# Value products of the second layer: one group of four heads per slot, or two groups of two

## The diff under test

`values` now takes a half. At the end of a slot the products of the first two heads of `ORDER = (1, 0, 3, 2)`, heads 1 and 0, are issued when two exponentials of the slot are done. Those of heads 3 and 2 are issued in the next slot, behind its third key-score product. Only the second half counts up `pv_done`. The last slot's second half stands ahead of the last batch's work. Products, tiles and their number stay the same.

```diff
-            def values(u, s):
+            def values(u, s, half):
                 k = u % NBUF
-                wait(exp_done, 4 * (u * QB + s) + 4)
-                if s == 0 and u:
+                wait(exp_done, 4 * (u * QB + s) + 2 * half + 2)
+                if s == 0 and u and not half:
                     wait(evac, u)
-                for j in range(4):
+                for j in ORDER[2 * half:2 * half + 2]:
                     last = mm(pv[32 * j:32 * j + VW, :], vb[k][:, s, :], pt[:, s % 2, j, :], start=(s == 0), stop=(s == QB - 1))
-                last.then_inc(pv_done, 1)
+                if half:
+                    last.then_inc(pv_done, 1)
...
             def last_batch(b):
 
+                values(U - 1, QB - 1, 1)
                 turn_out(U - 1)
...
                     key_scores(g, 2)
+                    if g:
+                        values((g - 1) // QB, (g - 1) % QB, 1)
                     if ahead:
                         max_scores(n + 1)
                     key_scores(g, 3)
...
                     key_scores(g + 1, 1)
-                    values(u, s)
+                    values(u, s, 0)
```

## What the kernel has to compute

```python
def _L1_attn_ref(x, Wq, Wk, Wv, memory, memory_norm, memory_weight):
    D_MODEL = 256; N_QUERY = 4; N_HEAD = 8; D_HEAD = 8      # x: (8, 512, 256)
    q = x @ Wq.T; k = x @ Wk.T; v = x @ Wv.T
    qh = q.reshape(b, s, N_QUERY, N_HEAD, D_HEAD)
    kh = k.reshape(b, s, N_HEAD, D_HEAD)
    vh = v.reshape(b, s, N_HEAD, D_HEAD)
    scores = jnp.einsum('bsqhd,bthd->bqhst', qh, kh) * scale
    probs = jax.nn.softmax(scores, axis=-1)
    a_dot = jnp.einsum('bqhst,bthd->bsqhd', probs, vh)
    ...
```

## Baseline

| | before |
|---|---|
| time, median of 3 runs | 2685.17 us (2678.53 to 2685.98) |
| the profiled execution's own time | 2676.04 us |
| its span | 2674.3 us |
| TensorE (PE) busy | 1981.5 us, 74% |
| VectorE (DVE) busy | 1805.5 us, 68% |
| ScalarE (ACT) busy | 1283.4 us, 48% |
| GpSimd (POOL) busy | 1219.9 us, 46% |
| mean granted TensorE clock | 0.876 |

### One profiled run, no edit

One profiled execution on the slowest core, in us unless ns is written; L12 is line 12 of the kernel. 1 busy time (PEld: TensorE's weight loads), 2 busy tenths in 40 slices (PEclk: granted clock), 3 DMA queues, 4 the chain that ended last, 5 costly groups with the idle time before them and its releaser, 6 DMA issues. The chain is left out here.

```text
span 2674.3 us, 41645 instructions
## 1 busy us (share of the span) xinstructions
PE 1981.5 (74%) x12156; PEld 982.0 (37%) x12157; DVE 1805.5 (68%) x4129; ACT 1283.4 (48%) x2820; POOL 1219.9 (46%) x1501
## 2 busy tenths in 40 slices
PE   4577887788786488888267887888888878885690
PEld 1243444444443277777112222222222222223460
DVE  3345767777768344444477988788888886875374
ACT  1244454445442155555136766666666657572130
POOL 1213556555646500000544556657575735245582
PEclk7788898998887699999569989898989889897795
DMA  4445554553228588776423232323232312133367
GB/s 107 132 138 166 186 181 160 169 165 113 91 68 239 146 256 250 236 240 214 124 84 89 73 81 79 100 66 87 63 88 62 86 30 61 54 90 104 73 98 203
DMA packets 337804, 338.00 MB, mean 126 GB/s; under 512 B 92908, under 2 KB 300899, under 8 KB 337626
## 3 DMA queue, kind: packets, MB, share of 16 engines
q1 hardware_dynamic: 282154, 223.58, 28.1%
q0 software_dynamic: 43520, 107.56, 14.4%
q10 hardware_dynamic: 11952, 4.71, 0.6%
HBM read 172.41 MB, written 178.31 MB: 131 GB/s over the span
## 5 line engine op out<-in xcount | busy, mean ns | idle before, releaser
L2038 DVE TENSOR_REDUCE negmax_l<-side_l 128x1 f32<-128x512 f32 x1024 | 672.3, 682 | 177.1 <-PE side_l L2380 170.0
L2002 ACT ACTIVATE we<-st_l 128x512 f32<-128x512 f32 x1024 | 547.4, 595 | 268.6 <-PE st_l L2392 263.6
L2380 PE MATMUL side_l<-we 48*128 48x512 bf16 x1024 | 355.2, 413 | 74.9 <-DVE negmax_l L2038 61.0
L790 DVE TENSOR_REDUCE negmax_l<-side_l 128x1 f32<-128x384 f32 (+3 forms) x512 | 241.3, 483 | 191.8 <-PE side_l L1118 187.9
L2392 PE MATMUL st_l<-we 51*128 51x512 bf16 x1024 | 345.2, 408 | 26.4 <-ACT we L2002 15.6
L749 ACT ACTIVATE wall<-st_l 128x256 f32<-128x256 f32 (+3 forms) x512 | 200.0, 435 | 247.2 <-PE st_l L1131 241.4
L2400 PE MATMUL pv_l<-we 128*32 128x512 f32 x2048 | 294.4, 649 | 1.5 <-ACT we L2002 0.4
L559 POOL DMA_INDIRECT xs_d<-hb_l,gidx x192 | 195.8, 1020 | 74.2 <-issue 56.2
L1117 PE MATMUL side_l<-wall 96*128 96x384 bf16 (+3 forms) x512 | 168.6, 332 | 82.0 <-DVE negmax_l L790 60.1
L2380 PEld LDWEIGHTS side_l<-we 48*128 48x128 bf16 x1024 | 74.0, 95 | 402.3 <-DVE negmax_l L2038 284.8
L1384 DVE COPY xT_e<-ps_x_e 128x512 f32<-128x512 f32 x128 | 82.6, 686 | 190.5 <-PE ps_x_e L1341 190.5
(11 more groups left out here) (421 smaller groups left out, 3906.9 us busy)
## 6 DMA issues: line engine op xcount, KB each, us to landing
xs_d<-zrow_l POOLq DMA_DIRECT2D x32, 1024.0 KB
xin_e<-xs_d SPq DMA_DIRECT2D x64, 512.0 KB, 5.0
ys_d<-y_e SPq DMA_DIRECT2D x64, 512.0 KB, 3.1
wall<-q_stack SPq DMA_DIRECT2D x32, 384.0 KB
we<-q_stack SPq DMA_DIRECT2D x128, 96.0 KB
acc_d<-fill_e POOLq DMA_DIRECT2D x18, 512.0 KB, 5.4
wall<-in_L_ffn_w_experts SPq DMA_DIRECT2D x8, 1024.0 KB, 9.8
wall<-in_L_ffn_w_experts SPq DMA_DIRECT2D x16, 512.0 KB, 7.4
```

The source lines that it names most:

```text
L790: V.tensor_reduce(negmax[:, u % 2, j, s:s + 1], side[:, n % 3, 0:(s + 1) * P], axis=AX.X, op=ALU.max, negate=True).then_inc(items, 1)
L2002: act(pt[:, s % 2, ORDER[o], :], st[:, (g * 4 + o) % 3, :], ACT.Exp, scale=scale).then_inc(exp_done, 1)
L2038: V.tensor_reduce(negmax[:, u % 2, max_col(j), s:s + 1], side[:, n % 3, :], axis=AX.X, op=ALU.max, negate=True).then_inc(items, 1)
L2380: mm(side[:, n % 3, :], qs[k][r:r + RD, h, s * P:(s + 1) * P], ks[k][r:r + RD, :], start=True, stop=True).then_inc(mx_done, 1)
```

## Measured

Slower: a run takes 3.7% more time than it did.

| | before | after |
|---|---|---|
| time, median | 2685.57 us (2678.53 to 2702.13, 4 runs) | 2785.83 us (2783.89 to 2791.43, 4 runs) |
| the profiled execution's own time | 2676.04 us | 2791.43 us |
| its span | 2674.3 us | 2789.6 us |
| TensorE busy | 1981.5 us, 74% | 2192.0 us, 79% |
| VectorE busy | 1805.5 us, 68% | 1819.2 us, 65% |

The kernel became slower: the ratio is 1.037, with a 95% interval of 1.0334 to 1.0406. The medians lie 100.3 us apart.

What follows compares the result with a forecast made beforehand. TensorE (81.9 of 100 us busy) and VectorE (83.5) were both taken as nearly full. A loop longer by 128 us, less some 8 us for earlier-ending waits, gave 2685 + 120 = 2805 us, range 2740 to 2875 us.

Steps and rivals of the forecast that it cites:

- The main cause: In each loop slot's value products, four heads run side by side in two passes; two heads would still need both.
- The bound: In the loop's 256 slots, TensorE (81.9 of 100 us busy) and VectorE (83.5) have little to spare.
- The cost of a second group: On TensorE, a half costs about 0.85 us like the whole, adding 256 x 0.85 = 218 us.
- What idle time takes up: TensorE's uneven idle time, 0.74 us a slot, hides 0.35 of the 0.85 us; 0.5 us a slot lengthens the loop.
- The waits that were to end earlier: Value products wait 32.0 us in all for ScalarE's exponential; at most 32 us back, some 8 us taken off.
- The other side: Loop: extra pass fits into TensorE's idle time, smoother scores cut VectorE's idle 20 us: 2665 us; chance of faster 0.07.

## Looking back

### Why the prediction was right, and where a term was off

**The main cause.** The change cuts the group of four value products that each of the loop's 256 slots had in two, with score products between the halves. The four heads write four different blocks of 32 output partitions. Each product shows in the trace as two instructions of 0.62 us; the first ones of all heads run side by side, then the second ones, in two passes. So the group of four heads takes 1.06 us, and a group of two takes 1.05 us. The same products kept TensorE busy 294.4 us before and 555.5 us after. With the halves put back side by side the kernel took 2680.39 us against 2677.46 us of the kernel before on the same chip; with the halves at the old place and a whole pair of score products between them it took 2802.01 us against 2682.43 us. The split, not the place, makes the loss. The prediction said so and forecast 2805 us; 2785.83 us was measured.

The Trainium skill, "TensorE: Matmul & The Clock Gate", Part 3 on packing small matmuls, states that products with outputs in different blocks of 32 partitions run concurrently, and that a pack lasts as long as one product plus about 4 ns for each further one. The traces agree nearly: 1.04, 1.05 and 1.06 us for one, two and four heads.

**The bound.** The prediction said that neither TensorE (81.9 of 100 us busy in a stretch) nor VectorE (83.5) had much to spare. For TensorE that held: over the whole loop of 256 slots it went from 82.6% busy to 93.2%. VectorE fell from 81.9% to 74.6%; it did the same work and waited longer for max-score products, 256.4 us instead of 170.0 over the execution.

**The cost of a second group.** The prediction put it at 0.85 us a slot, 218 us in all: two passes of 0.43 us, and nothing for getting into the group and out of it. TensorE's busy time in the loop rose by 213.6 us, which is close, but that agreement is luck. From the start of a group of two to the start of the product behind it the trace shows 0.99 us (1701.69 to 1702.68), and a pair of score products ahead of a group takes 0.31 us where a pair ahead of another pair takes 0.22 us; the medians over the loop are 0.99, 0.31 and 0.23 us. So the second group takes about 1.08 us of the array's time. The busy time grew by less, as it counts the tails of products (a score product is shown as 0.39 us though the next pair can start 0.22 us after it), and as the clock rose.

**What idle time takes up.** The prediction let 0.35 us of a slot hide, by judgement and not from a row. Of the 1.08 us, 0.43 us a slot lengthened the loop (110.5 us in all) instead of the 0.50 forecast, so 0.65 us did not show. TensorE's idle time in the loop fell from 182.5 to 79.4 us, 0.40 us a slot. Part of the rest is the clock: its mean grant in the loop rose from 0.93 to 0.97, so that fewer products ran at the lower of the two levels, 1.2 and 2.4 GHz. The mean score product shortened from 407 to 391 ns with a median unchanged at 386 to 387, and the mean value product from 649 to 622 ns. With about 1,000 pairs and 256 groups of two passes that is, as an estimate, 16 + 14 = 30 us, or 0.12 us a slot. No run isolates it, and 0.13 us a slot stays unassigned between the tails and this estimate. These are the two mis-sized terms. One was too low in what a group costs and the other too low in what is taken up, so they partly cancel: the forecast was 128 us for the loop and 120 with the term below, the loop gave 110.5 us. The medians lie 100.3 us apart, the profiled executions 115.4. That the total came this close is partly luck.

**The waits that were to end earlier.** The prediction read 32.0 us of waiting for ScalarE's exponential as time that could come back, and took off 8 us. That the value products no longer wait for the slot's last exponential came true: before, 80 of 256 groups started within 0.15 us of the exponential that they need, with the change one half of 512. In the program, the key-score product that stands ahead of each half in TensorE's order already waits for at least as many exponentials as the half does. But 31.6 of the 32.0 us were idle time of the weight loads and products of TensorE ran meanwhile; the products' own idle time before them was 1.5 us in all. Over the usual 0.32 us from the product ahead, those 80 groups started late by 3.5 us in all, an estimate from the trace. So there was less to win than 8 us, and no run measures it. ScalarE's copy of `pv`, on the other hand, waited 69.1 us for the products instead of 6.1 us, as the unit's sums end inside the next slot; the prediction has no term for that. How much it can cost was measured: with all four heads moved whole to that place, the copy waited 45.6 us and the kernel took 2695.89 us against 2677.46 us, 0.5%.

**The other side.** The prediction's way to a faster kernel was that the second group fits wholly into idle time. That did not happen. A TensorE that is idle 17% of a loop took up less than half of the 276 us (256 x 1.08) that the second groups need.

### What to carry to other kernels

Before a group of small products is divided for a smoother schedule, look at the group's length and its count: eight instructions of 0.62 us that end after 1.06 us run side by side, and here half of them took 1.05 us, as long as all. Keep together what shares the array, and move such a group only whole; the same holds for two products in different halves of the rows. When an edit for an experiment moves one product, look whether it tears a pair: here that added about 64 us to a run meant to isolate something else. An idle time that a view puts down to another engine is not yet time lost: here 31.6 of 32.0 us stood before weight loads while products ran. Look whether the products wait too, and whether what they need had long been done.

### What the runs showed of the hardware that was not expected

- Parallel pairs in the rows. A product on partitions from 0 and one on partitions from 64, each of 512 columns, start within 0.01 us of each other and both last 0.39 us. With one pair a slot torn in 248 slots the kernel took 2860.76 us, 183.3 us more than the kernel before on its chip; with it whole 2802.01 us, 119.6 us more on another chip. That is 64 us or 0.26 us a pair; a further pair starts 0.22 us behind the one before.
- The change between packings. With the change, a pair takes 0.31 us from its start to the start of a group of value products and 0.22 us to that of another pair (medians over the loop 0.31 and 0.23 us), so going from one layout of the array to the other seems to cost 0.09 us. The Trainium skill, "TensorEngine Tiling (Array Packing)", Key Properties, says that a change of tiling mode drains the engine; the timelines agree with it, but no run isolates this.
- A wait inside a group did not break it. With a semaphore wait between the second and the third head, eight instructions still ended after 1.06 us, when the exponentials were there in time.
